# Early-fusion transformer layer: pixels split by column and placed by transfers inside SBUF, in place of transposes on TensorE

## What was changed

The image is loaded with one row of pixels of a patch row (image, channel, row within the patch) to a partition: 96 partitions, by six transfers for a pair in place of one. ScalarE writes the high parts straight from these rows, turned so that the pixels of one column within the patch lie together (`pixel_columns`, 196 values padded to 208), in four chunks of four columns, and GpSimd writes the low parts (VectorE for the first pair alone). Then 12 transfers from SBUF to SBUF for each chunk, 48 for a pair, place both parts in `patches_T`, whose contraction rows now are (column group, channel, row), with the rows of `W_embed` loaded in the same order. `embed` has as many matmuls of the same size as before, and waits for all four chunks. The fills on TensorE, ScalarE and VectorE and the moves on ScalarE are gone. The buffers of `y`, `y_squared` and `z_norm` are shared with a weight stage to make room.

```diff
--- before.py
+++ after.py
+    RUNS = (4, 2)
+    CHUNKS = patch // RUNS[0]
+    TAPS = sum(RUNS)
+    PADDED = 208
+    px_rows = PAIR * channels * patch
+    PX_LOADED = PAIR * channels * 16
+    PAT_LOADED = PAIR * 2 * 3 * 16
+    x_img = x.rearrange("b c (g i) w -> (b c) i g w", i=patch)
+    w_runs = [w_embed.rearrange("(c i k a) d -> c k i a d", c=channels, i=patch, a=run) for run in RUNS]
...
-        raw = sb("raw_pixels", [px_rows, px_cols])
-        pix = sb("patch_pixels", [px_rows, grid, patch * patch])
-        patT = split("patches_T", [P, 2, PAIR * channels * patches])
-        we = split("w_embed", [P, 2 * channels, dim])
+        raw = sb("raw_pixels", [px_rows, grid, side])
+        col = split("pixel_columns", [px_rows, patch, PADDED])
+        patT = split("patches_T", [P, PAIR, TAPS, PADDED])
+        we = split("w_embed", [P, TAPS, dim])
...
-        FILL_NEEDS = [(1 if hi <= grid // 2 else 2) + 2 * half for half in range(2) for _, hi in FILL]
+        def raw_columns(q):
+            return raw[:, :, :].rearrange("p g (q j) -> p j g q", j=patch)[:, RUNS[0] * q:RUNS[0] * (q + 1)]
+        def columns(t, q):
+            return t[:, RUNS[0] * q:RUNS[0] * (q + 1), 0:patches].rearrange("p a (g q) -> p a g q", q=grid)
...
+            def load_pixels(pair):
+                if above_zero(CHUNKS * pair):
+                    sp.wait_ge(col_lo, CHUNKS * pair)
+                for bc in range(PAIR * channels):
+                    sp.dma_start(raw[bc * patch:(bc + 1) * patch, :, :],
+                                 x_img[bass.ds(pair * (PAIR * channels) + bc, 1)]).then_inc(px_loaded, 16)
+            def load_patches(pair, q, columns_done):
+                sp.wait_ge(col_lo, columns_done)
+                for part in range(2):
+                    for b in range(PAIR):
+                        at = b * channels * patch
+                        sp.dma_start(patT[part][2 * patch * q:2 * patch * (q + 1), b, 0:RUNS[0], :].bitcast(F32),
+                                     col[part][at:at + 2 * patch, RUNS[0] * q:RUNS[0] * (q + 1), :].bitcast(F32)
+                                     ).then_inc(pat_loaded[q], 16)
+                        for k in (2 * q, 2 * q + 1):
+                            sp.dma_start(patT[part][patch * k:patch * (k + 1), b, RUNS[0]:TAPS, :].bitcast(F32),
+                                         col[part][at + 2 * patch:at + 3 * patch, RUNS[1] * k:RUNS[1] * (k + 1), :].bitcast(F32)
+                                         ).then_inc(pat_loaded[q], 16)
...
+            for q in range(CHUNKS):
+                load_patches(0, q, q + 1)
+            load_pixels(1)
...
                 if kind in (SECOND, ODD):
-                    sp.wait_ge(px_moved, MOVES * (k + 1))
-                    sp.dma_start(raw[:, :], x_rows[bass.ds((k + 1) * px_rows, px_rows), :]
-                                 ).then_inc(px_loaded, 16)
+                    load_pixels(k + 1)
...
+                if kind in (SECOND, ODD, EVEN):
+                    for q in ((0, 1) if kind in (SECOND, ODD) else (2, 3)):
+                        load_patches(k + 1, q, CHUNKS * (k + 1) + q + 1)
...
+            def columns_lo(pair, q):
+                pool.wait_ge(col_hi, CHUNKS * pair + q + 1)
+                nc.gpsimd.tensor_tensor(columns(col[1], q), raw_columns(q), columns(col[0], q).bitcast(F32),
+                                        ALU.subtract).then_inc(col_lo, 1)
...
                 if at.ff:
                     hid_lo(m, 0, 1)
                     hid_lo(m, 0, 2)
+                if at.refill:
+                    columns_lo(k + 1, 0)
                 inverse_norm(n)
                 if at.ff:
                     hid_lo(m, 0, 3)
+                if at.refill:
+                    columns_lo(k + 1, 1)
+                if at.ff:
                     hid_lo(m, 0, 4)
                     hid_lo(m, 0, 5)
                 inverse_std(1, n)
...
                 if at.ff:
                     hid_lo(m, 1, 1)
+                if kind == EVEN:
+                    columns_lo(k + 1, 2)
+                if at.ff:
                     hid_lo(m, 1, 2)
+                if kind == EVEN:
+                    columns_lo(k + 1, 3)
...
-            def fill(j, pair, use, bank):
-                pe.wait_ge(px_moved, MOVES * pair + FILL_NEEDS[j])
-                lo, hi = FILL[j % 3]
-                if above_zero(use - 1):
-                    pe.wait_ge(tp_split, use - 1)
-                for g in range(lo, hi):
-                    src = pix[:, g, (j // 3) * HALF:(j // 3 + 1) * HALF]
-                    done = nc.tensor.transpose(tp[bank][:, (g - lo) * px_rows:(g - lo + 1) * px_rows], src,
-                                               ident[0:px_rows, 0:px_rows])
-                done.then_inc(transposed, 1)
-            def embed(f, patches_ready):
-                if patches_ready is not None:
-                    pe.wait_ge(tp_split, patches_ready)
+            def embed(f, pairs_ready):
+                if pairs_ready is not None:
+                    for q in range(CHUNKS):
+                        pe.wait_ge(pat_loaded[q], PAT_LOADED * pairs_ready)
                 dst = ab[2][:, 0:PAIR * patches].rearrange("p (b s) -> p b s", b=PAIR)
-                for c in range(channels):
-                    for half in range(2):
-                        done = mm3(dst, [w[:, 2 * c + half, f * P:(f + 1) * P] for w in we],
-                                   [p[:, half, :].rearrange("p (b s) -> p b s", b=PAIR)
-                                    [:, :, c * patches:(c + 1) * patches] for p in patT],
-                                   c == 0 and half == 0, c == channels - 1 and half == 1)
+                for a in range(TAPS):
+                    done = mm3(dst, [w[:, a, f * P:(f + 1) * P] for w in we],
+                               [q[:, :, a, 0:patches] for q in patT], a == 0, a == TAPS - 1)
                 done.then_inc(embedded, 1)
 
             def transpose_embedding(par, outs, use, bank):
...
                     pe.wait_ge(y_done, 3 * n + 3)
-                    embed(0, at.use("fill5") + 1)
+                    embed(0, k + 2)
...
+            def columns_hi(pair, q):
+                if above_zero(pair):
+                    act.wait_ge(pat_loaded[q], PAT_LOADED * pair)
+                hi_part(columns(col[0], q), raw_columns(q), px_loaded, PX_LOADED * (pair + 1), col_hi)
...
                 if at.refill:
-                    move_pixels(k + 1, 0)
+                    columns_hi(k + 1, 0)
                 weighed_hi(n, 0)
                 if at.refill:
-                    move_pixels(k + 1, 1)
+                    columns_hi(k + 1, 1)
                 weighed_hi(n, 1)
                 if at.ff:
                     tanh(m, 3)
                     hidden_hi(m, 0, 2)
-                if at.refill:
-                    fill_hi(0, at.use("fill0"), at.bank("fill0"))
                 squares(n, 0)
...
                 weighed_hi(n, 1)
-                if at.refill:
-                    fill_hi(4, at.use("fill4"), at.bank("fill4"))
+                if kind == EVEN:
+                    columns_hi(k + 1, 3)
                 if at.ff:
                     tanh(m, 4)
                     hidden_hi(m, 1, 2)
```

More of the change, by code:

```diff
@@ L59, in fusion_layer @@
     pairs = images // PAIR
[L60 to L64, removed]
-    HIDS = 4
-    MOVES = 4
-    x_rows = x.rearrange("b c (g i) w -> (b c g) (i w)", i=patch)
+    HIDS = 4
+    RUNS = (4, 2)
[7 more added lines that the diff above has]
+    w_runs = [w_embed.rearrange("(c i k a) d -> c k i a d", c=channels, i=patch, a=run) for run in RUNS]
     out_rows = out.rearrange("b s d -> (b s) d")
@@ L78, in fusion_layer @@
     ODD_USES = ("z0", "z1", "probs0", "probs1", "probs2", "h", "out0",
-              "out1", "fill0", "x0", "x1", "fill1", "fill2")
+              "out1", "x0", "x1")
     EVEN_USES = ("z0", "z1", "out0", "h", "probs0", "probs1", "probs2",
-              "fill3", "out1", "fill4", "fill5", "x0", "x1")
+              "out1", "x0", "x1")
     def left(uses, *skipped):
@@ L87, in fusion_layer @@
             SECOND: left(ODD_USES, "out"),
[L88 to L93, removed]
+            ODD_LAST: left(ODD_USES), EVEN_LAST: left(EVEN_USES),
+            END: left(ODD_USES, "h", "x")}
+    USE_WQK = 0
     USE_WV = USE_WQK + 1
     USE_H = USE_WV + 1
-    USE_FILLS = USE_H + 1
-    USE_GATE = USE_FILLS + HALF_FILLS
+    USE_GATE = USE_H + 1
     USE_X = USE_GATE + 3
@@ L179, in fusion_layer @@
         pT = split("probs_T", [half_rows, T, wide])
-        y = sb("y", [half_rows, T, dim])
-        ysq = sb("y_squared", [half_rows, T, dim])
+        yz_both = sb("y_z_norm", [P, 2, T, dim])
+        y, z = [yz_both[0:half_rows, i] for i in range(2)]
         h2_both = sb("h_mid", [P, 2, T, dim])
         h2 = [h2_both[0:half_rows, i] for i in range(2)]
-        z = sb("z_norm", [half_rows, T, dim])
         zT = split("z_T", [P, DC, wide])
@@ L193, in fusion_layer @@
```

(108 more changed lines are left out.)

22 lines of the change are left out of this document (removed).

## The program it belongs to

```python
# x (64,3,224,224), txt (64,77,256); all float32
patches = x.reshape(B,3,14,16,14,16).transpose(0,2,4,1,3,5).reshape(B,196,768)
h = patches @ W_embed + b_embed + pos_embed            # (64,196,256)
h = concat([h, txt], axis=1)                           # 273 tokens of 256
def attn(x):                                           # one head of 256
    q, k, v = x @ Wq.T, x @ Wk.T, x @ Wv.T
    y = softmax(q @ k.T) @ v + x
    return y / norm(y)
def ffn(x):                                            # integer weights, hidden 768
    return (silu(x @ wg.T) * (x @ wu.T)) @ wd.T        # each weight * 1/127
h = h + attn(layernorm(h))
h = h + ffn(layernorm(h))
```

## Where the time went without the edit

| | before |
|---|---|
| time, median of 3 runs | 1731.18 us (1729.53 to 1731.45) |
| profiled execution, span | 1730.1 us |
| TensorE (PE) busy | 1644.1 us, 95% |
| VectorE (DVE) busy | 1397.9 us, 81% |
| ScalarE (ACT) busy | 1036.3 us, 60% |
| GpSimd (POOL) busy | 731.8 us, 42% |
| transposes of `patch_pixels` on TensorE | 896 |
| moves of pixels on ScalarE, 84x896 | 128, 941 ns each |
| high parts of `patches_T` on ScalarE, 128x420 or 128x336 | 192, median 570 ns |
| low parts of `patches_T` on VectorE, same shapes | 192, median 586 ns |
| `hid_T_lo` on GpSimd, 128x273 | 384, mean 734 ns |
| DMA queue's share of the 16 engines | 14.4% |
| shortest landing of a transfer, 768 KB of weights | 4.7 us |

### Profiler output for the unedited kernel

How to read it: one execution, slowest core, us unless ns; L and a number is a source line. 1 busy time by engine, 2 the same in 40 slices (tenths; PEclk the granted TensorE clock), 3 DMA queues, 4 the chain that set the end, 5 groups by cost and what they waited for, 6 DMA issues and landing times.

```text
span 1730.1 us, 42090 instructions
## 1 busy us (share of the span) xinstructions
PE 1644.1 (95%) x12912; PEld 1600.7 (93%) x12912; DVE 1397.9 (81%) x3478; ACT 1036.3 (60%) x2957; POOL 731.8 (42%) x1238
## 2 busy tenths in 40 slices
PE   5689999999999999999999999999999999999997
PEld 4589999999999999999999999999999999999986
DVE  3568889888888888888988888888888888888885
ACT  3356666666566665666665666666666666566653
POOL 0225345434444444444543534543444444444452
PEclk9789999999999999999999999999999999999999
DMA  5101111101111101111110111110111110111000
GB/s 157 31 4 46 43 38 44 43 10 44 43 38 44 44 21 32 44 39 42 44 34 18 44 43 38 44 43 11 44 43 38 44 44 21 31 44 41 12 16 21
DMA packets 31628, 66.05 MB, mean 38 GB/s; under 512 B 2892, under 2 KB 28658, under 8 KB 28914
## 3 DMA queue, kind: packets, MB, share of 16 engines
q1 hardware_dynamic: 31602, 65.72, 14.4%
HBM read 47.81 MB, written 17.89 MB: 38 GB/s over the span
## 4 chain that ended last, share of the span: by engine, by line
PE 73%; DVE 18%; issue 6%; ACT 2%; DMA 1%; POOL 0%; DVEq 0%; POOLq 0%; SPq 0%; ACTq 0%
PE feed_forward L620 14%; PE feed_forward L621 13%; PE attention L501 11%; PE attention L502 11%; PE attention L503 11%; DVE h_mid L1186 8%; PE transposing L555 4%; DVE z_norm L1206 3%; PE transposing L672 3%; PE transposing L595 3%; PE transposing L524 3%; PE transposing L547 2%; ACT tanh L951 2%; DVE hid L1229 1%; DVE patches_T_lo L1141 1%
## 5 line engine op out<-in xcount | busy, mean ns | idle before, releaser
L419 POOL TENSOR_TENSOR hid_T_lo<-hid,hid_T_hi 128x273 fp32r<-128x273 f32 x384 | 277.1, 734 | 272.2 <-ACT hid_T_hi L889 272.1
L1229 DVE TENSOR_TENSOR hid<-gated,feed_forward 128x273 f32<-128x273 f32 x384 | 166.2, 433 | 96.3 <-PE feed_forward L621 80.1
L620 PE MATMUL feed_forward<-z_T_hi,w_up_T_hi 128*128 128x274 f32 x768 | 228.6, 315 | 1.3 <-DVE gated L1220 1.3
L620 PE MATMUL feed_forward<-z_T_hi,w_gate_T_hi 128*128 128x274 f32 x768 | 220.4, 305 | 0.0
L389 POOL TENSOR_TENSOR minus_mean<-mean_var,minus_one 98x3 f32<-98x3 f32 x64 | 12.3, 192 | 475.9 <-DVE mean_var L1199 475.9
L621 PE MATMUL feed_forward<-z_T_lo,w_up_T_hi 128*128 128x274 f32 x768 | 210.4, 291 | 0.0
L621 PE MATMUL feed_forward<-z_T_lo,w_gate_T_hi 128*128 128x274 f32 x768 | 210.0, 290 | 0.0
L620 PE MATMUL feed_forward<-hid_T_hi,w_down_T_hi 128*128 128x274 f32 x768 | 203.6, 297 | 2.7 <-POOL hid_T_lo L419 2.7
L889 ACT ACTIVATE hid_T_hi<-hid 128x273 fp32r<-128x273 f32 x384 | 164.5, 428 | 65.3 <-DVE hid L1229 62.3
L621 PE MATMUL feed_forward<-hid_T_lo,w_down_T_hi 128*128 128x274 f32 x768 | 199.5, 290 | 0.0
L951 ACT ACTIVATE tanh<-feed_forward 128x273 f32<-128x273 f32 x384 | 151.8, 395 | 73.3 <-PE feed_forward L621 68.5
(11 more groups left out here) (123 smaller groups left out, 5260.7 us busy)
## 6 DMA issues: line engine op xcount, KB each, us to landing
raw_pixels<-in_x SPq DMA_DIRECT2D x32, 1176.0 KB
out_h<-result SPq DMA_DIRECT2D x64, 196.0 KB
h<-in_txt SPq DMA_DIRECT2D x64, 77.0 KB
out_h<-result SPq DMA_DIRECT2D x64, 77.0 KB
w_stage<-in_L_tok_W_embed SPq DMA_DIRECT2D x1, 768.0 KB, 10.1
result<-in_L_ffn_w_gate SPq DMA_DIRECT2D x1, 768.0 KB, 9.2
result<-in_L_ffn_w_up SPq DMA_DIRECT2D x1, 768.0 KB, 4.8
result<-in_L_ffn_w_down SPq DMA_DIRECT2D x1, 768.0 KB, 4.7
```

Source lines behind the costliest of these rows:

```text
L419: nc.gpsimd.tensor_tensor(hidT[1][:, c, 0:tokens], hid[HID(m_par, c)][:, :], hidT[0][:, c, 0:tokens].bitcast(F32), ALU.subtract).then_inc( ...
L620: nc.tensor.matmul(dst, weights[0], right[0], start=start, stop=False)
L1229: nc.vector.tensor_tensor(hid[HID(m_par, c)][:, :], ga[c % 2][:, :], fb[(2 * c + 1) % 3][:, 0:tokens], ALU.mult).then_inc(hid_done, 1)
```

## Timing with the edit

The edit cost 40.7% of the run time.

The changed kernel takes 2434.27 us (median of 4 runs, 2431.94 to 2435.5) against 1730.86 us for the kernel before: a ratio of 1.4067 (95% interval 1.4047 to 1.4087), 703 us slower. The forecast was slower, but 1885 us, and the time lies far outside the range of 1775 to 1990 us.

A forecast was written before the change was run, and what follows sets the result against it. The prediction took TensorE to set the time. Against about 2.0 us saved a body it set a 5 to 8.5 us wait at embed(0), a net loss of say 5 us, 31 x 5 = 155 us: 1885 us, range 1775 to 1990 us.

The forecast's parts named there:

- TensorE sets the time: Steady part: TensorE is busy 49.05 of 50 us, and one body of two images takes 51.32 us.
- 28 transposes are worth 2.0 us a body: TensorE chain in each body: five transposes add 0.36 us, so removing 28 saves about 2.0 us, 62 us over 31 bodies.
- embed(0) waits for the last chunk: Each body: the last chunk lands at 913 to 915, while TensorE would come to embed(0) at about 906.7.
- two low parts of 2.0 us: GpSimd's densest stretch, before embed(0): two low parts of 784 elements, estimated at 2.0 us each, the last chunk done at 910.0.
- 12 transfers at up to 0.32 us: Queue ahead of embed(0): 12 transfers issued after the last low part, 3.8 us if small ones cost what the store does.
- 1.5 us to land: After the issue, before embed(0): some 1.5 us to land, an estimate, since the page showed no small transfer.
- a wait of 5 to 8.5 us: TensorE at embed(0): it stands 5 to 8.5 us in each body until the last chunk has landed.
- where 5 went into the forecast: Whole body: net loss 4 to 7 us, less what the other engines catch up, say 5; 31 x 5 = 155 us.
- the low part ahead of hid_lo 4 and 5: Odd slot, GpSimd: this low part may cost down(0) another 1 us.
- the later one_over_norm of the even slot: The same two low parts push one_over_norm back by 3 us, hidden behind the wait at embed(0).
- what the other engines catch up: Each body: deducted from the net loss of 4 to 7 us, leaving say 5 us.

## Looking back

### Why the prediction was right in direction and wrong in size

**The main cause of the measured outcome** is the issue of 48 small transfers a pair on one queue, 24 of them in a row behind the even slot's first low part and ahead of `embed(0)`. TensorE waits 16.8 us of each 72.1 us body for them. With the transfers left out after the first pair the kernel took 2027.72 us in place of 2434.27: 407 of the 703 us. With the same bytes in half as many transfers it took 2182.70 us; with a third of the bytes in as many transfers, 2422.73 us. Number counts, bytes don't. The share depends on the order of counting: with GpSimd's low parts cut to a quarter first (2300.17 us), leaving out the transfers takes away 514 us more (1786.47 us), since what the low parts delay in the even slot is hidden behind the long wait as long as that wait stands. The transfers are worth 407 to 514 us, the low parts 134 to 241.

**What the second part is.** Without transfers the kernel still took 2027.72 us; with GpSimd's low parts cut to a quarter of their columns as well, 1786.47 us (the lightest kernel below). So 241 us then hang on the low parts, 8.0 us a body. By the traces of one body each, 3.0 us are a longer wait for x_T_lo in the even slot, where one_over_norm stands behind two low parts, 2.1 us a longer wait for hid_T_lo in the odd slot, and 2.9 us matmuls at the lower clock that follows such waits. In the odd slot VectorE's h_mid (0.47 us alone) took 3.80 us and ended 0.28 us after GpSimd's run of hid_T_lo, low part and hid_T_lo; moved to the end of the slot, the low parts stretched three z_norm from 2.3 to 6.6 us instead (2079.27 us); kept past z_norm they left it at 2.29 us. The Trainium skill, "SBUF — State Buffer", section "Who interferes with whom", says that a VectorE instruction with two SBUF inputs contends with a GpSimd instruction that reads SBUF, and so does one in a 2-port mode, which tensor_scalar can enter, over a shared port pair that works as a lock: the later of them blocks until the other is done. The traces agree on which operations are held: h_mid has two SBUF inputs and z_norm is a tensor_scalar, while bn, which reads one SBUF input and writes SBUF, took 1.06 us for three beside a hid_T_lo and the same with GpSimd idle. They go further in one point: h_mid stood through three GpSimd instructions in a row, not one. That the place of the low parts costs, and not their amount, is argued from traces and not shown by a time: the placement that avoids h_mid and z_norm took 1962.86 us, but its body exceeds the lightest kernel's by 5.7 us, which are 4.5 us of new waits behind the late image and text loads and 2.8 us of slow clock, less 1.7 us of other waits that went.

**The third part** is the start and what the transposes did not give. With transfers and most of the low parts gone, 56 us of the 703 remain (1786.47 against 1730.86). In the changed kernel the first one_over_norm comes 61 us late, at 141.8 us, since 48 transfers of the first pair are issued ahead of the attention weights, and 48 of the second ahead of a text load. In the lightest kernel it comes 38 us late, and the 63 slots from there on take 17 us more.

Point by point:

- *Predicted: TensorE sets the time, and 28 transposes are worth 2.0 us a body.* Their time on TensorE was read rightly: its busy time in a body is 48.70 us in the lightest kernel against 50.42, at full clock in both. But the body did not shrink, 51.87 against 51.36 us, because TensorE's idle time rose from 0.94 to 3.17 us, with waits for x_T_lo, hid_T_lo and z_norm. What is saved on TensorE came back as waits on VectorE and GpSimd. That kernel still gives GpSimd four small low parts a body (0.70 us each), so whether all of it would come back without them is open.
- *Predicted: embed(0) waits for the last chunk, two low parts of 2.0 us, then 12 transfers at up to 0.32 us, 3.8 us in all, then 1.5 us to land; a wait of 5 to 8.5 us.* This is the step that failed. The mechanism was right, the low parts were near (2.26 us), the landing too (1.9 to 2.2 us), but the issue was mis-sized: from the end of the last low part the queue needed 12.2 us (1076.40 to 1088.62) in place of 3.8, and TensorE waited 16.8 us. A transfer costs the queue 0.63 us from start to start, twice the 0.32 us assumed, so its own 12 take 7.6 us. And at that price the 12 transfers of the chunk before are not done in time: 4.6 us of them were left, and 24 stand in one row of 15.1 us, not 12. The 0.32 us was the duration of a store's record. The distance between two stores of the kernel before was already 0.55 us:

```profile
879.87 0.36 SPq L326 DMA_DIRECT2D out_h<-result  x1
```

  The next store started at 880.42. The records of the small transfers themselves last 0.5 to 0.6 us, which no profile of before could show. The sum was also read low: its own figures give 8.6 us of waiting, the upper end of its 5 to 8.5 us, and with 1 us for the odd slot and 2.0 us saved a net loss of 7.6 us a body, where 5 went into the forecast; the measured loss is 20.8.
- *Predicted: in the odd slot the low part ahead of hid_lo 4 and 5 may cost down(0) another 1 us.* It was 3.0 us a body, in waits for hid_T_lo, since the low part held h_mid for 3.8 us, and with it the hidden activations behind it in VectorE's order. That GpSimd's work stretches VectorE's was in the profile before: z_norm had a shortest time of 0.40 us and a median of 0.82, and where the shortest h_mid took 0.47 us, another took 1.97, while GpSimd worked without a gap from 857.16 to 859.49:

```profile
858.09 1.40 POOL L419 TENSOR_TENSOR hid_T_lo<-hid,hid_T_hi 128x273 fp32r<-128x273 f32 x2
...
857.80 1.97 DVE L1186 SCALAR_TENSOR_TENSOR h_mid<-y,one_over_norm,h 98x256 f32<-98x256 f32 x1
```

- *Predicted: the later one_over_norm of the even slot is hidden behind the wait for the transfers.* So it was. Once the transfers were left out it came to light, as a wait of 4.3 us for x_T_lo.
- *Left out: the clock.* After a wait of 16.8 us TensorE ran at 1.2 GHz for about 4 us. Its busy time per body is 52.17 us where the same matmuls take 48.70 at 2.4 GHz: 3.5 us more. Not all of it belongs to the long wait: in the kernel with all transfers and the low parts cut to a quarter, where the wait for hid_T_lo in the odd slot is 0.9 us in place of 3.0, the busy time was 50.94 us, so about 2.2 us follow the long wait and 1.2 us the waits for hid_T_lo. The 20.8 us of the body are then 19.0 us more idle, 3.5 us of slow clock, less 1.7 us of transposes.
- *Left out: the start,* 61 us.
- *Predicted: what the other engines catch up while TensorE waits lessens the loss.* Little came of it: the waits of 16.8 and 3.0 us stand in the body in full. The wait stands ahead of nearly all that the next slot does.

### What to carry to other kernels

Count the transfers on a queue before the bytes, and price each by the distance between the starts of neighbouring issues, 0.5 to 0.65 us here; a layout change that needs many transfers of 16 or 32 partitions has to be packed into few, or issued long before it is needed (the second was not tried here). When work moves to GpSimd, ask which VectorE operations lie beside it: here the h_mid with two inputs in SBUF and the tensor_scalar z_norm were held while it lasted, bn and those that read PSUM were not. Before counting a gain from lighter TensorE work, ask which chain stands next in line: here 1.7 us less of TensorE work a body came back as 2.2 us more of waiting.

### What the runs showed of the hardware that was not expected

- The issue of a transfer inside SBUF took 0.63 to 0.65 us of the queue whether it moved 13, 26, 52, 104 or 208 KB; image loads in a row started 0.51 to 0.55 us apart. The Trainium skill, "DMA: Bandwidth & Descriptors", section "Rules for kernel authors", says to coalesce many small transfers, and that more issuing engines save only issue time. The first agrees with 2182.70 against 2434.27 us; of the second no run here shows anything.
- Some VectorE operations on SBUF alone (h_mid, z_norm) can be held over several GpSimd instructions that follow each other closely: 3.80 us for an h_mid of 0.47, 6.64 us for three z_norm.
- The clock also fell around short waits: in the kernel without transfers TensorE stood still 4.3 us ahead of the projection and was then granted 0.50 for the next 4 us; with the low parts begun when z_norm is done it stood still 3.15 us and was then granted 0.50 for the next 6 us, in which it was busy 4.63 us.
